# Neighbourhood attention: weighing with values stationary in four column tiles, and heads chosen by masked projection

## The chip, the cores and the metric

The kernel runs on one core of one Trainium2 chip. The metric is device time in microseconds of one execution, the median of a few runs. The core has five engines that work side by side: TensorE (matrix products; PE in the profile, its weight loads PEld), VectorE (DVE), ScalarE (ACT), GpSimd (POOL) and SyncE, whose queue (SPq) only issues transfers here. Each engine takes its own instructions in program order, and engines wait for each other with semaphores.

## The reference

A batch of 8 images with 128 channels of 56 x 56 pixels goes through two layers:

- Attention: `x + y`, where `y` is neighbourhood attention of the channel-normalized `x`. There are 16 heads of 8 channels. Each pixel attends to a 7 x 7 window of pixels (moved inwards at the borders), the logits get a learned bias by relative position, and then come softmax, the weighted sum of the window's values, and a 128 x 128 projection with a bias vector.
- A mixture of experts: each of the 25088 pixels is normalized and routed to 2 of 8 experts (128 to 512 to 128, ReLU), and the gated sum of the two is added.

The attention's core, as the reference writes it, for every offset `t` of the window:

```python
l = jnp.einsum('bhijd,bhijd->bhij', q, kac) + bias_i[:, :, bj][None]
attn = jax.nn.softmax(logits, axis=-1)
out = out + attn[..., t, None] * vac
y = out @ proj_w.T + proj_b
```

## The kernel before

**Tiling.** An image is cut into 7 pairs of strips, 56 pairs in all. A strip is 4 rows, cut into 14 tiles of 4 x 4 = 16 pixels (`NQ`). All 16 pixels of a tile look into one window of 10 x 10 = 100 keys (`NKEY`); a mask in the bias removes what lies outside each pixel's own 7 x 7. Two tiles are a unit, 7 units a strip, 14 units a pair (`UPP`). One unit has 4 blocks: 2 tiles by 2 halves of 8 heads, each with 8 heads x 16 pixels = 128 query rows and 100 keys.

**A unit's way.** TensorE makes the scores (line 513, bf16 and fp16 parts, the two halves of heads on two halves of the array's rows). VectorE adds the bias and finds the row maximum (line 681). ScalarE takes the exponential (line 1060). TensorE turns the four 128 x 100 blocks round (line 522), ScalarE evicts them as `pt` (line 1068). In `weigh` (line 536) TensorE multiplies: the turned probabilities of a block, 100 x 128, are the stationary operand, and 65 columns of the value window `vwin` stream through: 64 channels of eight heads and a column of ones, which gives the softmax sum. The result has 128 query rows, and each row holds the values of all eight heads of its half, of which one is its own.

**Choosing the head.** `sums` (line 692) takes the reciprocal of the four sums of each row, `own_head` (line 699) multiplies it into a 0/1 mask of the row's own head, and `pick` (line 709) multiplies the 256 values with that, into `om`. GpSimd's `split_l` (line 961) makes the low part of `om` for a product in two parts. Once a strip, `fold_heads` (line 549) multiplies with a matrix of identities, 14 tiles x 2 parts, which brings the result to channels x pixels; ScalarE evicts it (`o_evict`, line 1075); `proj` (line 494) multiplies with the projection's weights, and VectorE's `add_res` (line 717) adds the bias vector and the residual, loaded by the sync queue (`load_res`) and stored after it (`store_x1`).

**Order.** The order on each engine is written out by hand. Every engine's `body(I, J, par)` runs through 14 slots `m`. In a slot TensorE does scores of unit m, transposes of unit m - 3 (`L_T`), weighing of unit m - 4 (`L_V`), and then a step of other stages where the slot has one: the normalization and q, k, v of pair I = J + 3 (`A_STEPS`, slots 1, 3, 8, 9, 10, 12), the router of pair J - 2 (`R_STEPS`, slots 4, 5, 10), the fold (slots 13 and 6) and the projection (slots 1 and 8). VectorE does the bias of unit m, then reciprocal, own head and picking of unit m - 5 (`L_P`), then its steps. Scores have one buffer: those of the next unit wait for the bias of this one. The results of weighing have two (banks 4 and 5). The rows of values lie in DRAM with 129 elements a pixel (`VW`: 64 values, a one, 64 values), and the windows are loaded from there.

After the 56 pairs the routing tables are made, and the expert layer follows, with code of its own.

Of the kernel before, what the change touches and what calls it, by code (L numbers as in the profile page):

```python
# [33 lines left out]
TS = 4  # L34
KW = TS + KSZ - 1
NKEY = KW * KW
NQ = TS * TS
# [11 lines left out]
VW = 2 * 64 + 1  # L49
# [9 lines left out]
TURN = 128 + NQ + 8 + 128  # L59
# [17 lines left out]
L_T, L_V, L_P, L_H, L_F = 3, 4, 5, 6, 7  # L77
# [5 lines left out]
AVW = 66  # L83


def build(nc, x, qkv_w_t, rpb, proj_w_t, proj_b, w_router, w1, b1, w2, b2, cst, win, cst2, out):
# [9 lines left out]
    with ExitStack() as ctx:  # L96
# [21 lines left out]
        fold = cst_sb[:, 128:128 + NQ]  # L118
        own = cst_sb[:, 128 + NQ:128 + NQ + 8]
        avg = cst_sb[:, 128 + NQ + 8:TURN]  # L120
# [23 lines left out]
        def asb(name, shape, dt=FP32):  # L144
# [30 lines left out]
        rec = asb("rec", [128, 4])  # L175
        orec = asb("orec", [128, 4, 8])
        fold_b = asb("fold_b", [128, NQ], BF16)
        oml = asb("oml", [128, 2, UNITS, 4, 64], FP16)
        om = asb("om", [128, 2, UNITS, 4, 64])
        osb = asb("osb", [C, 2, STRIP])  # L180
# [33 lines left out]
        om_h = om[:].bitcast(BF16)[:, :, :, :, 1::2]  # L214
# [6 lines left out]
        ps_val = [bank[i][:, 0:4 * AVW].rearrange("p (a k) -> p a k", a=4)[:, :, 0:64] for i in (4, 5)]  # L221
        ps_sum = [bank[i][:, 64:64 + 2 * 2 * AVW].rearrange("p (t c) -> p t c", t=2)[:, :, 0:2] for i in (4, 5)]
        ps_own = [bank[i][:, 320:352].rearrange("p (k h) -> p k h", k=4) for i in (4, 5)]
# [4 lines left out]
            x_in mean_done xc_done sq_done sub_done th_done oml_done  # L228
            var_done ve_done root_done spread_done xn_done q_done q_h q_out k_done k_h k_out v_done v_out v_store q_exp0 q_exp1
            v_in0 v_in1 s_done max_done exp_done t_done av_done rec_done orec_done om_done  # L230
            o_done o_out proj_done proj_out bias_out near_in0 near_in1 xres_in0 xres_in1 x1_store0 x1_store1
# [4 lines left out]
        with nc.Block() as block:  # L236
# [34 lines left out]
            FOLD, EVICT, PROJECT = UNITS - 1 + L_F, UNITS + L_F, UNITS + L_F + 1  # L271
# [30 lines left out]
            def _(sp):  # L302
# [66 lines left out]
                def body(I, J, par):  # L369
# [63 lines left out]
            def _(pe):  # L433
# [3 lines left out]
                pe.wait_ge(s["zeroed"], 2)  # L437

# [86 lines left out]
                def weigh(J, m, par):  # L525
# [14 lines left out]
                def fold_heads(J, st):  # L540

                    pe.wait_ge(s["oml_done"], UPP * J + UNITS * (st + 1))
                    if not (isinstance(J, int) and J == 0 and st == 0):
                        pe.wait_ge(s["proj_out"], 2 * J + st)
                    if st == 0 and not early(J, 2):
                        pe.wait_ge(s["r_cap"], J)
                    for t in range(NTILE):
                        for n, part in enumerate((om_h, oml)):
                            mm = pe.matmul(ps_o[:, t * NQ:(t + 1) * NQ],
# [39 lines left out]
                def body(I, J, par):  # L589
                    if J is not None:  # L590
                        pe.wait_ge(s["k_out"], J + 2 if not isinstance(J, int) else min(J + 2, PAIRS))
                    for m in range(UPP):
# [12 lines left out]
                        if J is not None:  # L605
                            for d, step in ((FOLD, fold_heads), (PROJECT, proj)):
                                if strip_ends(J, m, par, d):
                                    step(*strip_ends(J, m, par, d))
# [876 lines left out]
```

## Time and profile before

| | |
|---|---|
| median of 3 runs | 2880.77 us (2880.51 to 2890.62) |
| the profiled execution's own time | 2888.97 us |
| its span, first to last instruction | 2887.1 us |
| TensorE busy: matmuls, weight loads | 2611.9 us (90%), 2177.2 us (75%) |
| VectorE busy | 2207.1 us (76%) |
| ScalarE busy | 2095.4 us (73%) |
| GpSimd busy | 1583.7 us (55%) |
| transfers | 377.36 MB, mean 131 GB/s |

The shares are means over stages with different limits. A matmul's duration in the profile holds the time that it needs to run through the array, so matmuls overlap in it; how far apart they start is the span of a row of several, less the duration of one, divided by their count less one. An fp32 matmul appears as two instructions, a bf16 one as one.

### The profile page before, as it was taken

To read this page: it belongs to the slowest core of one execution; us is meant where nothing else is said; L and a number is where in the kernel's file an instruction comes from. 1 tells how busy PE (TensorE), PEld (TensorE's weight loads), DVE (VectorE), ACT (ScalarE), POOL (GpSimd) and SP (SyncE) were. 2 spreads that over 40 slices of the span, in tenths; PEclk is the share of its full clock that TensorE was granted. 3 is DMA by queue.
4 is the path that set the end of the run, shared out by engine and by line. 5 is a ranking of instruction groups with operands and counts; after the bars stand their busy time and mean duration, and the time that the engine had idled before them with its cause. 6 is when DMAs were issued, how large, how long until landed. Compare 5 with 4: busy or idle time off the path is not lost. (4 is left out here: it accounts for less than half of the span.)

```text
span 2887.1 us, 100193 instructions
## 1 busy us (share of the span) xinstructions
PE 2611.9 (90%) x31450; PEld 2177.2 (75%) x31451; DVE 2207.1 (76%) x11775; ACT 2095.4 (73%) x5724; POOL 1583.7 (55%) x2025
## 2 busy tenths in 40 slices
PE   3789999999999999999999999999939999999733
PEld 2578888888888888888888888888826666677522
DVE  2458888888888888888888888888758888888656
ACT  0358888888888888888888888888837777777500
POOL 2025555555555555555555555556657777777700
PEclk9689999999999999999999999999969999999955
DMA  2476665666666566666656656666475445445398
GB/s 46 105 138 127 130 133 128 134 131 133 132 134 132 130 131 130 130 131 134 132 128 128 129 128 129 133 130 128 108 134 124 116 117 118 114 118 114 91 277 243
DMA packets 713929, 377.36 MB, mean 131 GB/s; under 512 B 422528, under 2 KB 669984, under 8 KB 713504
## 3 DMA queue, kind: packets, MB, share of 16 engines
q1 hardware_dynamic: 660704, 235.97, 44.0%
q10 hardware_dynamic: 24192, 81.67, 8.6%
q0 software_dynamic: 28608, 54.48, 6.3%
q8 instruction: 214, 3.51, 0.6%
q14 instruction: 211, 1.73, 0.2%
HBM read 233.43 MB, written 98.11 MB: 115 GB/s over the span
## 5 line engine op out<-in xcount | busy, mean ns | idle before, releaser
L1060 ACT ACTIVATE pr<-sc,nmx 128x100 f32<-128x100 f32 x3136 | 921.6, 370 | 49.7 <-DVE nmx L681 49.0
L961 POOL TENSOR_TENSOR oml<-om 128x256 f16<-128x256 f32 x784 | 479.9, 612 | 768.2 <-DVE om L709 759.5
L536 PE MATMUL bank<-vwin,pt 100*128 100x65 f32 x6272 | 802.3, 271 | 6.5 <-issue 6.2
L536 PEld LDWEIGHTS bank<-vwin,pt 100*128 100x128 f32 x6272 | 770.5, 194 | 11.6 <-issue 6.8
L681 DVE CUSTOM_DVE_ANT_0 sc<-bank,near 128x100 f32<-128x100 f32 x3136 | 633.6, 257 | 182.9 <-PE bank L513 165.1
L1068 ACT ACTIVATE pt<-bank 100x512 f32<-100x512 f32 x784 | 460.8, 588 | 177.1 <-PE bank L522 168.1
L1404 ACT ACTIVATE work<-bank,b_sb 128x512 f32<-128x512 f32 (+1 forms) x735 | 436.7, 700 | 167.5 <-PE bank L1280 165.7
L1386 POOL DMA_INDIRECT yrows<-ye,meta x420 | 449.7, 1071 | 154.6 <-issue 109.8
L522 PE MATMUL bank<-cst_sb,pr 128*100 128x128 f32 x3136 | 509.9, 286 | 0.0
L929 POOL DMA_INDIRECT xrows<-rows,idx x448 | 433.9, 969 | 114.8 <-issue 74.5
L513 PE MATMUL bank<-kimg,held 64*128 64x100 bf16 (+1 forms) x9408 | 382.6, 214 | 56.8 <-DVE nmx L681 53.6
L513 PEld LDWEIGHTS bank<-kimg,held 64*128 64x128 bf16 (+1 forms) x9408 | 254.0, 95 | 170.0 <-issue 78.1
L1331 DVE TENSOR_TENSOR work<-work 128x512 bf16<-128x512 f32 x420 | 290.2, 691 | 103.4 <-ACT work L1404 93.8
L522 PEld LDWEIGHTS bank<-cst_sb,pr 128*100 128x100 f32 x3136 | 312.3, 129 | 75.3 <-ACT pr L1060 0.3
L709 DVE TENSOR_TENSOR om<-bank,orec 128x256 f32<-128x256 f32 x784 | 332.4, 424 | 26.7
L1280 PE MATMUL bank<-xT,held 128*128 128x512 bf16 x1260 | 291.3, 381 | 49.6 <-DMA xT<-xrows 41.8
L1294 PEld LDWEIGHTS bank<-held,work 128*128 128x128 bf16 x5040 | 290.1, 98 | 24.9 <-issue 0.5
L1294 PE MATMUL bank<-held,work 128*128 x5040 | 298.4, 219 | 0.0
L681 DVE DVE_READ_ACCUMULATOR2_ANT nmx<- 128x1 f32 x3136 | 259.4, 83 | 1.4
L1280 PEld LDWEIGHTS bank<-xT,held 128*128 x1260 | 115.2, 98 | 190.7 <-issue 65.8
L699 DVE TENSOR_TENSOR orec<-bank,rec 128x32 f32<-128x32 f32 x784 | 150.1, 191 | 27.2
L1314 PE MATMUL bank<-cst_sb,ys 112*128 112x112 f32 x224 | 56.5, 407 | 102.7 <-DVE ys L1360 102.7
(132 smaller groups left out, 2990.8 us busy)
## 6 DMA issues: line engine op xcount, KB each, us to landing
vwin<-v_pix SPq DMA_DIRECT2D x1120, 60.5 KB
near<-bias_rows ACTq DMA_DIRECT2D x112, 600.0 KB, 4.8
work<-yrows SPq DMA_DIRECT2D x112, 224.0 KB, 3.9
held<-qring SPq DMA_DIRECT2D x896, 14.0 KB
v_pix<-vrow SPq DMA_DIRECT2D x56, 225.8 KB
xin<-in_x SPq DMA_DIRECT2D x56, 224.0 KB
xres<-in_x SPq DMA_DIRECT2D x112, 112.0 KB
x<-xres SPq DMA_DIRECT2D x112, 112.0 KB
```

Of the source, the lines that this page charges most:

```text
L513: mm = pe.matmul(ps_s[blk][:, t, :], q_, kh_[rows_], start=n == 0, stop=n == 2)
L522: mm = pe.transpose(ps_t[m % 2][0:NKEY, k * 128:(k + 1) * 128], pr[:, ring(m, par), k, :], ident)
L536: mm = pe.matmul(bank[4 + m % 2][:, at:at + 65], pt[:, m % 2, 2 * t + blk, :], vwin[:, st, 2 * u + t, 64 * blk:64 * blk + 65], start=True, ...
L681: i = v.tensor_tensor_reduce(out=sc[:, ring(m, par), k, :], in0=ps_s[k % 2][:, k // 2, :], in1=near[:, st, ct, k, :], scale=-1.0, scalar=- ...
L929: g.indirect_dma_start(out=xrows, out_offset=bass.IndirectOffsetOnAxis(ap=idx[:, par, j, n:n + 1], axis=0), in_=rowsi[:, par, j, n, :], in ...
L961: g.tensor_tensor(oml[:, st, u], om[:, st, u], om_h[:, st, u], ALU.subtract).then_inc(s["oml_done"], 1)
L1060: i = a.activation(pr[:, r, k, :], sc[:, r, k, :], ACT.Exp, bias=nmx[:, r, k:k + 1], scale=-1.0)
L1068: i = a.activation(pt[:, m % 2].rearrange("p a q -> p (a q)"), ps_t[m % 2][0:NKEY, :], ACT.Copy)
L1280: mm = pe.matmul(ps_h[f][:, :], a_[:, w], xT[:, r % XR, part, :], start=n == 0, stop=n == 2)
L1294: mm = pe.matmul(o[:, g * C:(g + 1) * C], a_[:, slot, tok], b_[:, w], start=f == 0 and g == 0 and n == 0, stop=f == FC - 1 and g == 3 and ...
L1386: g.indirect_dma_start(out=yrows, out_offset=bass.IndirectOffsetOnAxis(ap=meta[:, r, q, 1:2].bitcast(U32), axis=0), in_=ye[:, r % XR, q, : ...
L1404: j = a.activation(h[:, slot], ps_h[f][:, :], ACT.Relu, bias=b1_sb[:, bass.ds(e * FC + f, 1)])
```

## The change

The weighing is turned round. The values are now the stationary operand: of each tile four blocks of 32 channels (4 heads), 100 keys x 32 channels, each in a column tile of its own of the array (the output's partitions 32g to 32g + 31). The 64 probability columns of these four heads (4 heads x 16 pixels) stream. Afterwards a block of ones, 100 x 32, is stationary in each column tile, and 128 probability columns (both tiles) stream, so that the softmax sums stand on all 32 partitions. The output is channels x (tile, head of four, pixel): 128 x 128 for values, and the same for sums. VectorE takes the reciprocal of the 128 x 128 sums and multiplies, into `on`. In each group of 64 columns, a channel has its own head's values in one of four heads' columns. The projection chooses them: four matmuls per strip, each with the projection's weights where the rows of channels of other heads are zero (`proj_g`), summed in PSUM. The fold, its eviction, the split into two parts on GpSimd and the own-head product fall away; the projection stands in the slot where the fold stood. The rows of values in DRAM have 128 elements, evicted by ScalarE with one instruction instead of two, and the sync queue loads the first strip's residual ahead of the queries' copies.

```diff
-VW = 2 * 64 + 1
+VW = C
-L_T, L_V, L_P, L_H, L_F = 3, 4, 5, 6, 7
+L_T, L_V, L_P = 3, 4, 5
-            FOLD, EVICT, PROJECT = UNITS - 1 + L_F, UNITS + L_F, UNITS + L_F + 1
+            PROJECT = UNITS + L_P + 1
...
                     windows(J, 1, tail and J == PAIRS - 1)
+                    load_res(J, 0)
                     if more:
                         spread_q(J + 1, 1 - par)
                     if not early(J, 1):
                         store_x1(J - 1, 1)
-                    load_res(J, 0)
...
                 def proj(J, st):
-                    pe.wait_ge(s["o_out"], 2 * J + st + 1)
-                    pe.matmul(ps_o, proj_w_sb[:], osb[:, st], start=True, stop=True)\
-                        .then_inc(s["proj_done"], 1)
+                    pe.wait_ge(s["om_done"], UPP * J + UNITS * (st + 1))
+                    if not (isinstance(J, int) and J == 0 and st == 0):
+                        pe.wait_ge(s["proj_out"], 2 * J + st)
+                    if st == 0 and not early(J, 2):
+                        pe.wait_ge(s["r_cap"], J)
+                    for h in range(GH):
+                        mm = pe.matmul(ps_o.rearrange("p (r t c) -> p r t c", r=TS, c=TS), proj_g[:, h, :],
+                                       on[:, st, :, h, :].rearrange("p t (r c) -> p r t c", c=TS),
+                                       start=h == 0, stop=h == GH - 1)
+                    mm.then_inc(s["proj_done"], 1)
...
+                    keys = pt[:, m % 2].rearrange("k (t b) q -> k t (b q)", t=2)
+                    o = bank[4 + m % 2]
                     for t in range(2):
-                        for blk in range(2):
-                            at = (2 * t + blk) * AVW - blk
-                            mm = pe.matmul(bank[4 + m % 2][:, at:at + 65], pt[:, m % 2, 2 * t + blk, :],
-                                           vwin[:, st, 2 * u + t, 64 * blk:64 * blk + 65], start=True, stop=True)
+                        for g in range(4):
+                            mm = pe.matmul(o[32 * g:32 * g + 32, t * 64:t * 64 + 64], vwin[:, st, 2 * u + t, 32 * g:32 * g + 32],
+                                           keys[:, t, 64 * g:64 * g + 64], start=True, stop=True)
+                    for g in range(4):
+                        mm = pe.matmul(o[32 * g:32 * g + 32, 128:256].rearrange("p (t k) -> p t k", t=2), ones_k[:],
+                                       keys[:, :, 64 * g:64 * g + 64], start=True, stop=True)
                     mm.then_inc(s["av_done"], 1)
...
+                v.tensor_tensor(proj_g[:], proj_w_sb[:].unsqueeze(1).to_broadcast([C, GH, C]),
+                                own.unsqueeze(2).to_broadcast([C, GH, C]), ALU.mult).then_inc(s["split_w"], 1)
...
-                    v.reciprocal(rec[:].rearrange("p (t b) -> p t b", t=2), ps_sum[m % 2]).then_inc(s["rec_done"], 1)
+                    v.reciprocal(rec[:], ps_sum[m % 2]).then_inc(s["rec_done"], 1)
...
+                    v.tensor_tensor(on[:, st, 2 * u:2 * u + 2].rearrange("p t h q -> p (t h q)"), ps_val[m % 2], rec[:],
+                                    ALU.mult).then_inc(s["om_done"], 1)
...
-                    for blk in range(2):
-                        i = a.activation(vrow[:, :, 65 * blk:65 * blk + 64],
...
+                    a.activation(vrow[:].rearrange("p n c -> p (n c)"), ps_a[0:HALF, :], ACT.Copy).then_inc(s["v_out"], 1)
```

## Rows read from the trace of the kernel before

**Rows 1.** Two stretches: length, busy of PE, PEld, DVE, ACT, POOL; clock; DMA
```profile
195.00:2088.00 1893.00, 1854.11 (x23964) 1634.09 (x23963) 1555.44 (x10452) 1584.38 (x4787) 1062.27 (x1506) 1.00 0.62 129
2141.00:2887.00 746.00, 627.64 (x6524) 442.21 (x6524) 550.32 (x847) 436.65 (x735) 449.71 (x420) 0.89 0.57 144
```

**Rows 2.** Chain of waits, longest pieces: start, length, what; the first and the last
```profile
2141.36 3.73 DMA xT<-xrows
...
2874.71 3.43 DMA out<-oo
```

**Rows 3.** The projection's line: duration ns min/median/max, first and last start
```profile
L494 PE MATMUL bank<-osb,proj_w_sb x224: 352/353/740, 144.8 to 2088.5; 128*128 128x224 f32 x112
```

**Rows 4.** One pair, columns as in the first group
```profile
1002.29:1037.51 35.22, 34.51 (x447) 30.38 (x447) 28.99 (x195) 29.39 (x90) 19.82 (x29) 1.00 0.58 112
```

**Rows 5.** TensorE in order of time, two slots: start, length, line, what, count
```profile
1004.84 0.54 PE L494 MATMUL bank<-osb,proj_w_sb 128*128 128x224 f32 x2
1005.31 0.49 PE L513 MATMUL bank<-kimg,held 64*128 64x100 bf16 x12
1005.73 0.64 PE L522 MATMUL bank<-cst_sb,pr 128*100 128x128 f32 x4
1006.21 1.00 PE L536 MATMUL bank<-vwin,pt 100*128 100x65 f32 x8
1007.15 0.49 PE L513 MATMUL bank<-kimg,held 64*128 64x100 bf16 x12
...
1008.05 1.00 PE L536 MATMUL bank<-vwin,pt 100*128 100x65 f32 x8
1008.89 0.90 PE L461 MATMUL bank<-cst_sb,sq 128*112 128x1 f32 x8
```

**Rows 6.** The same later in the pair: a wait, and the fold's first matmul
```profile
1030.39 0.49 PE L513 MATMUL bank<-kimg,held 64*128 64x100 bf16 x12 [0.71 <-DVE nmx L681]
...
1034.90 0.17 PE L549 MATMUL bank<-fold_b,om 128*128 128x16 bf16 x1
...
1035.69 0.47 PE L513 MATMUL bank<-kimg,held 64*128 64x100 bf16 x12
```

**Rows 7.** Groups by line and shape: busy, mean ns, idle before, releaser
```profile
L536 PE MATMUL bank<-vwin,pt 100*128 100x65 f32 x6272 | 802.3, 271 | 6.5 <-issue 6.2
...
L681 DVE CUSTOM_DVE_ANT_0 sc<-bank,near 128x100 f32<-128x100 f32 x3136 | 633.6, 257 | 182.9 <-PE bank L513 165.1 <-DMA near<-bias_rows 10.0 <-issue 3.0
...
L513 PE MATMUL bank<-kimg,held 64*128 64x100 bf16 x6272 | 382.6, 215 | 56.8 <-DVE nmx L681 53.6 <-issue 2.5
...
L461 PE MATMUL bank<-cst_sb,sq 128*112 128x1 f32 x448 | 53.1, 240 | 4.0 <-ACT sq L1006 4.0
```

**Rows 8.** The same view, VectorE's operations around the weighing, and small ones
```profile
L709 DVE TENSOR_TENSOR om<-bank,orec 128x256 f32<-128x256 f32 x784 | 332.4, 424 | 26.7
...
L699 DVE TENSOR_TENSOR orec<-bank,rec 128x32 f32<-128x32 f32 x784 | 150.1, 191 | 27.2
L692 DVE RECIPROCAL rec<-bank 128x4 f32<-128x4 f32 x784 | 139.4, 178 | 1.1 <-PE bank L536 0.6
...
L776 DVE RECIPROCAL rows<-eg 112x4 f32<-112x4 f32 x56 | 10.0, 179 | 9.2 <-ACT eg L1111 4.3
...
L758 DVE TENSOR_TENSOR gapr<-gap,rs 112x4 f32<-112x4 f32 x56 | 8.5, 152 | 4.2 <-POOL rs L915 4.2
```

**Rows 9.** The same view, what leaves GpSimd and ScalarE
```profile
L961 POOL TENSOR_TENSOR oml<-om 128x256 f16<-128x256 f32 x784 | 479.9, 612 | 768.2 <-DVE om L709 759.5
...
L1075 ACT ACTIVATE osb<-bank 128x224 f32<-128x224 f32 x112 | 39.1, 349 | 0.5 <-PE bank L549 0.5
...
L1032 ACT ACTIVATE vrow<-bank 112x256 f32<-112x256 f32 x112 | 37.0, 383 | 49.1 <-PE bank L487 49.1
```

**Rows 10.** The sync queue's waits: for what, us in total, times, longest
```profile
SPq L360 <- DVE xres L717: 270.5, 56, 10.8
...
SPq L356 <- DMA x<-xres: 0.8, 1, 0.8
```

More of the change, by code:

```diff
@@ L117, in build @@
         ident = cst_sb[:, 0:128]
-        fold = cst_sb[:, 128:128 + NQ]
-        own = cst_sb[:, 128 + NQ:128 + NQ + 8]
-        avg = cst_sb[:, 128 + NQ + 8:TURN]
+        own = cst_sb[:, 128:128 + GH]
+        avg = cst_sb[:, 128 + GH:TURN]
         proj_w_sb = sb("proj_w_sb", [C, C])
@@ L532, in weigh @@
                         pe.wait_ge(s["om_done"], n - 1)
+                    keys = pt[:, m % 2].rearrange("k (t b) q -> k t (b q)", t=2)
+                    o = bank[4 + m % 2]
                     for t in range(2):
-                        for blk in range(2):
-                            at = (2 * t + blk) * AVW - blk
-                            mm = pe.matmul(bank[4 + m % 2][:, at:at + 65], pt[:, m % 2, 2 * t + blk, :],
-                                           vwin[:, st, 2 * u + t, 64 * blk:64 * blk + 65], start=True, stop=True)
-                    mm.then_inc(s["av_done"], 1)
[L540 to L549, printed above, removed]
-                                           part[:, st, t // 2, 2 * (t % 2):2 * (t % 2) + 2, :].rearrange("p b c -> p (b c)"),
-                                           fold_b[:], start=n == 0, stop=n == 1)
-                    mm.then_inc(s["o_done"], 1)
+                        for g in range(4):
[4 more added lines that the diff above has]
+                                       keys[:, :, 64 * g:64 * g + 64], start=True, stop=True)
+                    mm.then_inc(s["av_done"], 1)
                 def r_turn(Q, par):
@@ L605, in body @@
                         if J is not None:
-                            for d, step in ((FOLD, fold_heads), (PROJECT, proj)):
-                                if strip_ends(J, m, par, d):
-                                    step(*strip_ends(J, m, par, d))
+                            if strip_ends(J, m, par, PROJECT):
+                                proj(*strip_ends(J, m, par, PROJECT))
                 pairs(pe, body)
-                for m in range(L_F + 2):
+                for m in range(PROJECT - UNITS + 1):
                     for d, step in ((L_T, transposes), (L_V, weigh)):
@@ L613, in _ @@
                             step(*back(PAIRS, m, PAIRS % 2, d))
-                    for d, step in ((FOLD, fold_heads), (PROJECT, proj)):
-                        if strip_ends(PAIRS, m, PAIRS % 2, d):
-                            step(*strip_ends(PAIRS, m, PAIRS % 2, d))
+                    if strip_ends(PAIRS, m, PAIRS % 2, PROJECT):
+                        proj(*strip_ends(PAIRS, m, PAIRS % 2, PROJECT))
                 for Q in (PAIRS - 2, PAIRS - 1):
@@ L630, in _ @@
                 v.wait_ge(s["cst_in"], 16)
-                v.tensor_copy(fold_b[:], fold)
-                for i in range(2):
-                    v.tensor_copy(ps_own[i], own.unsqueeze(1).to_broadcast([128, 4, 8]))
+                v.wait_ge(s["w_in"], 48)
+                v.tensor_tensor(proj_g[:], proj_w_sb[:].unsqueeze(1).to_broadcast([C, GH, C]),
+                                own.unsqueeze(2).to_broadcast([C, GH, C]), ALU.mult).then_inc(s["split_w"], 1)
                 v.wait_ge(s["c_small"], 32)
@@ L811, in body @@
                             if old:
-                                own_head(*old)
-                                pick(*old)
+                                divide(*old)
                         if I is not None and m in A_STEPS:
@@ L826, in _ @@
                 pairs(v, body)
-                for m in range(L_F + 2):
+                for m in range(PROJECT - UNITS + 1):
                     if m < L_P:
@@ L979, in _ @@
                 pairs(g, body)
-                for m in range(L_H):
-                    split_l(*back(PAIRS, m, PAIRS % 2, L_H))
                 places_ = sorted(SCATTERS)
@@ L1143, in _ @@
                 pairs(a, body)
-                for m in range(L_F + 2):
+                for m in range(PROJECT - UNITS + 1):
                     if m < L_T:
@@ L1420, in constants @@
     ident = np.eye(128)
-    fold = (p[:, None] % NQ == np.arange(NQ)).astype(np.float32)
-    own = (p[:, None] // NQ == np.arange(8)).astype(np.float32)
+    own = (p[:, None] // HD % GH == np.arange(GH)).astype(np.float32)
     avg = np.full((128, 128), 1.0 / C)
     turn = (p[:, None] // NQ == p // NQ) & (p[:, None] % NQ == NQ - 1 - p % NQ)
-    cst = np.concatenate([ident, fold, own, avg, turn], 1).astype(np.float32)
+    cst = np.concatenate([ident, own, avg, turn], 1).astype(np.float32)
     win = np.full((TS, TS, 3, 3, KW, KW), MASKED, np.float32)
```

76 lines of the change are left out of this document (20 added, 56 removed).

## The prediction

> **What bounds the kernel now.** Read first the table of stretches [rows 1]. The span has two large parts. From 195 to 2088 us the attention pairs run, with TensorE busy 98% of the time at a granted clock of 1.00 (the 2.4 GHz level); from 2141 us on the expert layer runs. Next the chain of waits [rows 2]: its first piece starts at 2141.36 us and its last lies at 2874.71 us, so it speaks of the expert layer alone, which the change does not touch. I hold those 746 us constant and argue about the attention pairs. Third, the projection's matmuls [rows 3]: 224 instructions, two to a strip, so 112 strips in 56 pairs, from 144.8 to 2088.5 us; (2088.5 - 144.8) / 111 x 2 gives 35.0 us a pair. Fourth, one whole pair [rows 4]: of 35.22 us TensorE is busy 34.51, ScalarE 29.39, VectorE 28.99, GpSimd 19.82. TensorE's only large wait in it is 0.71 us for VectorE [rows 6], and 34.51 + 0.71 = 35.22. So TensorE is the bound, and what it gains or loses per pair is passed on one for one. VectorE's largest wait is for TensorE (165.1 us in all), GpSimd's is for VectorE (759.5 us) [rows 7, 9]: these engines have slack.
>
> **TensorE, weighing: what goes.** A slot (one unit of two tiles) is scores, transposes, weighing, then perhaps a step of another stage. Scores start at 1005.31, transposes at 1005.73, weighing at 1006.21, the next scores at 1007.15 [rows 5]. The four fp32 matmuls appear as 8 instructions, two passes each; they take 1.00 us with a mean of 0.27, so they start (1.00 - 0.27) / 7 = 0.104 us apart. What paces them is the weight load: a pass streams only 65 columns. How fast a pass streams is seen in the projection, 224 columns, two passes, 0.54 us with 0.353 each: 0.187 us apart, two cycles of 2.4 GHz per column. 65 columns are then 0.054 us, and 0.104 is the load of 128 fp32 columns; the variance step, loads of 112 columns against streams of one, shows the same with (0.90 - 0.24) / 7 = 0.094 us [rows 5, 7].
>
> **What comes.** Eight value matmuls of 64 columns and four ones matmuls of 128 columns, all with 32-column weights, so 24 passes and 24 loads. By the load rate above 32 columns are about 0.027 us, 0.65 us for all 24: no longer the pace. By the stream rate a value pass is 0.053 us and a ones pass 0.107 us; one after another that is 16 x 0.053 + 8 x 0.107 = 1.71 us, against 0.78 us now (7 x 0.104 + 0.054). What decides is how far the four column tiles run side by side. No row of before shows column tiles; the nearest are row tiles. The scores' 12 matmuls alternate between two halves of the rows and start (0.49 - 0.215) / 11 = 0.025 us apart though 100 columns at one cycle are 0.042 us [rows 5, 7]: two do run at once. So the bounds of the body are 1.71 us (no overlap) and 24 x 0.025 = 0.60 us (overlap until that spacing is all that is left). I take a value between, for this reason: the scores get their overlap because neighbours in program order lie on different tiles, while here the two passes of one fp32 matmul are neighbours on the same tile (the projection's two passes start a full stream apart). The second pass must wait for the first; the next tile's first pass can start beside the second, and then the same again. So a value matmul costs about one pass, 0.055 us, and a ones matmul 0.109: 8 x 0.055 + 4 x 0.109 + 0.107 for the last pass = 0.98 us. That is two tiles at a time, not four, and 0.20 us more than now.
>
> The row shows only that overlap stops where neighbours share a tile. The Trainium skill, TensorE: Matmul & The Clock Gate, section Part 3: Packing small matmuls, says that matmuls start and end strictly in program order and only weight loads move ahead; by that no later tile may overtake a waiting second pass, and the body stays at 0.98 us; without it the four tiles would fill up and it would be the 0.60.
>
> **Change of tiling.** Scores' last matmul ends its stream at about 1005.31 + 11 x 0.025 + 0.042 = 1005.63 and transposes start at 1005.73: 0.10 us. Weighing's last pass ends at 1006.21 + 0.73 + 0.054 = 1006.99 and scores start at 1007.15: 0.15 us. Between steps of the full array there is 0.06 (1008.83 to 1008.89) [rows 5]. I read 0.10 to 0.15 us as the price of changing the array's tiling; now it is paid twice a slot, afterwards three times. Into weighing: today the 0.11 us load hides the last transpose's stream; afterwards stream 0.107 + change 0.10 + load 0.03, so +0.13 us. Out of weighing: as now in the 4 slots where scores follow (0, 2, 7, 11), +0.10 in the 10 where another full-array step follows. A slot grows by 0.20 + 0.13 = 0.33 us, or 0.43: 4 x 0.33 + 10 x 0.43 = 5.6 us a pair. With no price for the change of tiling it would be 14 x 0.20 = 2.8.
>
> **Fold and projection.** The fold (28 matmuls from 1034.90, scores at 1035.69) frees 0.79 us a strip, the projection (1004.84 to 1005.31) 0.47 [rows 5, 6]. In their place stand four projections of eight passes, 8 x 0.187 + 0.10 = 1.60 us. Per pair 2 x (1.60 - 1.26) = +0.7 us.
>
> **VectorE.** Out go reciprocal, own-head product and picking, 0.178 + 0.191 + 0.424 = 0.79 us a slot [rows 8]. In come a reciprocal and a product of 128 elements from PSUM. The product: from 32 elements at 191 ns to 256 at 424 is 1.04 ns an element, so 0.29 us. The reciprocal has been seen on 4 elements only, 179 ns where a product of 4 takes 152 [rows 8]. If the 27 ns are a fixed cost, 128 elements take 0.29 + 0.03 = 0.32 us; if they are a slower element, 6.75 ns each, 0.29 + 128 x 0.00675 = 1.15 us. I take 1.15, since a start cost should not hang on the operation so much. VectorE's pair is then 28.99 - 14 x 0.79 + 14 x 1.44 = 38.1 us (26.5 by the other end). The Trainium skill, VectorE: DVE Perf Modes, section First, the fixed hardware budget, says that reciprocal is divided out with a repeat count of 8; if that is eight cycles an element, 128 elements at the page's 0.96 GHz are an estimated 1.07 us of streaming, and the slot would be 0.1 us longer; the trace of before does not show it.
>
> **The rest.** ScalarE loses two evictions of 0.349 us a pair, and its two value copies of 0.383 become one of twice the size; GpSimd loses 14 x 0.612 us [rows 9]. Both have slack, so nothing comes back. The projection moves from two slots after the fold to the fold's place, where VectorE's result of the strip's last unit is two slots old; the residual's add follows it, and scores of the next slot stand behind the projection in any case. The division's wait for a free `on` is for a projection six slots back: nothing. On the sync queue the residual load stands ahead of the 16 query copies; its own wait is for a store issued before it, 0.8 us in all today, while the queue sits 270.5 us waiting for the adds [rows 10], and the copies are wanted a pair later: nothing. The rows of v shrink from 129 to 128 elements; no wait of TensorE ends with a transfer there: nothing. Setup swaps two small copies for one product of 512 columns (about 0.7 us).
>
> **Sum.** TensorE 34.51 + 5.6 + 0.7 = 40.8 us a pair; VectorE at 38.1 stays just below, so the wait stays at about 0.7. 56 x 6.3 = 353 us on the profiled execution's own 2888.97: 3242. The median of the runs lies 8 us below it: 3234, said as 3230.
>
> **Rivals.** (1) *Four tiles at once.* For it: the scores overlap as far as their tiles allow. The Trainium skill, TensorEngine Tiling (Array Packing), section Theoretical Speedup, promises up to 4 times for 32 columns. The body is then 0.60 us and TensorE 40.8 - 14 x 0.38 = 35.5; VectorE with 38.1 and about 1 us of waits becomes the bound, 39.1: +3.9 x 56 = 218, 3100 us. (2) *No overlap of column tiles.* Against it: row tiles overlap. Body 1.71, TensorE 40.8 + 14 x 0.73 = 51.0: +16.5 x 56 = 922, 3800 us. (3) *Faster side: four tiles at once and a reciprocal at stream rate.* VectorE falls to 26.5 and TensorE decides alone: 35.5 with the 0.13 and 0.10 us changes of tiling paid, 32.7 without. It wins once these changes cost under half of what I read, and gives -2.0 to +0.9 us a pair, 2770 to 2930 us. Against it: both ends must hold. (4) *VectorE's reciprocal is nearer 1.4 us*, with TensorE as forecast: 41.6 us a pair and about 42.5 with waits, 3290 us.
>
> **How the numbers follow.** Forecast with (4) 0.62, own range 3140 to 3330; (1) 0.18; (2) 0.13; (3) 0.07. The range 3080 to 3400 leaves out (2) and (3). Half a per cent, 14 us, is about what a measurement of this kernel can tell from no change. Faster by more: 0.05, within: 0.02, both from (3); slower: 0.93.
>
> **What would show it.** Right: pairs of about 41 us; weighing's 24 passes spread over about 0.98 us, starting in twos; a gap of 0.1 us or more before them; projection 1.5 us; a reciprocal near 1.15 us. Wrong: passes four at a time at 0.025 us, or TensorE waiting for VectorE by several us a pair (1); passes 0.053 us apart throughout (2); a reciprocal near 0.3 us together with the first (3).

## The result, and the profile after

| | before | after |
|---|---|---|
| median of 4 runs each, side by side | 2882.36 us (2880.51 to 2890.62) | 2934.08 us (2932.66 to 2938.49) |
| the profiled execution's own time | 2888.97 us | 2934.89 us |
| TensorE busy, first stretch | 98% | 92% |
| VectorE busy, first stretch | 82% | 93% |

The ratio is 1.018 (95% interval 1.015 to 1.020): slower, as forecast, but by 52 us where the forecast had 350. 2934 lies far below the range's 3080.

First the two stretches, columns as in [rows 1]: length, busy of PE, PEld, DVE, ACT, POOL; clock; DMA.

```profile
195.00:2088.00 1893.00, 1747.83 (x32420) 1236.74 (x32419) 1761.54 (x9341) 1504.84 (x4463) 586.49 (x726) 1.00 0.57 126
2193.00:2933.00 740.00, 606.13 (x6420) 442.32 (x6524) 552.09 (x847) 436.77 (x735) 447.89 (x420) 0.89 0.58 146
```

No engine is at its limit: TensorE 1747.83 and VectorE 1761.54 of 1893 us. The projection's line answers to [rows 3]: duration, first and last start.

```profile
L496 PE MATMUL bank<-on,proj_g x896: 352/353/739, 121.0 to 2142.9; 128*128 128x224 f32 x180
```

A projection has eight passes now, so 896 are 112 strips. (2142.9 - 121.0) / 111 x 2 = 36.4 us a pair, against 35.0. The same two numbers divide the result: the first projection comes 23.8 us earlier than before, the last 54.4 later, so the pairs cost 78.2 us; from the last projection to the end the execution is 8.5 us shorter; 78.2 - 23.8 - 8.5 = 45.9, the difference of the two profiled executions.

TensorE in order of time, as in [rows 5] and [rows 6]: start, length, line, what, count, and in brackets the idle time before it.

```profile
1007.10 0.47 PE L517 MATMUL bank<-kimg,held 64*128 64x100 bf16 x12
1007.50 0.64 PE L526 MATMUL bank<-cst_sb,pr 128*100 128x128 f32 x4
1008.07 0.43 PE L541 MATMUL bank<-pt,vwin 100*32 100x64 f32 x16
1008.32 0.40 PE L544 MATMUL bank<-pt,ones_k 100*32 100x128 f32 x8
1008.65 0.49 PE L517 MATMUL bank<-kimg,held 64*128 64x100 bf16 x12
1009.07 0.64 PE L526 MATMUL bank<-cst_sb,pr 128*100 128x128 f32 x4
1009.90 0.43 PE L541 MATMUL bank<-pt,vwin 100*32 100x64 f32 x16 [0.19 <-DVE on L693]
1010.12 0.43 PE L544 MATMUL bank<-pt,ones_k 100*32 100x128 f32 x8
1010.48 1.02 PE L453 MATMUL bank<-xin,cst_sb 128*128 128x448 f32 x2
...
1015.00 0.95 PE L458 MATMUL bank<-cst_sb,sq 128*112 128x1 f32 x8
...
1022.04 1.78 PE L496 MATMUL bank<-on,proj_g 128*128 128x224 f32 x8
1023.75 0.47 PE L517 MATMUL bank<-kimg,held 64*128 64x100 bf16 x12
...
1036.97 0.49 PE L517 MATMUL bank<-kimg,held 64*128 64x100 bf16 x12 [0.74 <-DVE nmx L673]
```

The whole weighing, from its first value pass to the next step, takes 0.58 us (1008.07 to 1008.65, 1009.90 to 1010.48); it took 0.94 and 0.84 [rows 5]. The variance step behind a weighing lasts 0.95 us (line 458), and lasted 0.90 [rows 5]. And TensorE now waits for VectorE in many slots, by 0.2 us for the product `on`, by 0.74 for the bias.

The groups by shape (busy, mean ns, idle before, releaser), answering to [rows 7] and [rows 8]:

```profile
L684 DVE RECIPROCAL rec<-bank 128x128 f32<-128x128 f32 x784 | 747.0, 953 | 0.7
L673 DVE CUSTOM_DVE_ANT_0 sc<-bank,near 128x100 f32<-128x100 f32 x3136 | 630.1, 257 | 68.8 <-PE bank L517 35.3 <-DMA near<-bias_rows 10.3 <-issue 3.3
L517 PE MATMUL bank<-kimg,held 64*128 64x100 bf16 x6272 | 382.7, 215 | 81.5 <-DVE nmx L673 74.0 <-issue 6.6
L541 PE MATMUL bank<-pt,vwin 100*32 100x64 f32 x12544 | 339.9, 225 | 80.8 <-DVE on L693 60.8 <-ACT pt L1033 17.5 <-DMA vwin<-v_pix 2.1
L693 DVE TENSOR_TENSOR on<-bank,rec 128x128 f32<-128x128 f32 x784 | 228.6, 292 | 27.0
```

VectorE's wait for scores has fallen from 165.1 to 35.3 us, TensorE's for the bias has risen, and one for the product has come.

### The profile page after: what moved, and what is told of

It is laid out like the page before. It is cut to its first block and busy times, and to the rows that moved or that the text cites. A ratio compares the mean times of both kernels' runs of the same rounds, so it can differ in the third digit from the quotient of the medians.

```text
span 2933.1 us, 117619 instructions
## 1 busy us (share of the span) xinstructions
PE 2535.9 (86%) x41426; PEld 1803.2 (61%) x41531; DVE 2494.3 (85%) x10989; ACT 2073.7 (71%) x5556; POOL 1105.6 (38%) x1241
## 5 line engine op out<-in xcount | busy, mean ns | idle before, releaser
L684 DVE RECIPROCAL rec<-bank 128x128 f32<-128x128 f32 x784 | 747.0, 953 | 0.7
L673 DVE CUSTOM_DVE_ANT_0 sc<-bank,near 128x100 f32<-128x100 f32 x3136 | 630.1, 257 | 68.8 <-PE bank L517 35.3
L541 PE MATMUL bank<-pt,vwin 100*32 100x64 f32 x12544 | 339.9, 225 | 80.8 <-DVE on L693 60.8
L541 PEld LDWEIGHTS bank<-pt,vwin 100*32 100x32 f32 x12544 | 220.9, 109 | 239.2 <-issue 205.7
L1233 PE MATMUL bank<-xT,held 128*128 128x512 bf16 x1156 | 268.2, 381 | 70.6 <-DMA xT<-xrows 42.0
L544 PE MATMUL bank<-pt,ones_k 100*32 100x128 f32 x6272 | 325.4, 274 | 0.0
L693 DVE TENSOR_TENSOR on<-bank,rec 128x128 f32<-128x128 f32 x784 | 228.6, 292 | 27.0
L896 POOL TENSOR_TENSOR rs<-ve,powc 112x4 f32<-112x4 f32 x56 | 57.9, 1034 | 409.0 <-ACT nm L1048 409.0
```

The costliest lines, as they stand in the source:

```text
L541: mm = pe.matmul(o[32 * g:32 * g + 32, t * 64:t * 64 + 64], vwin[:, st, 2 * u + t, 32 * g:32 * g + 32], keys[:, t, 64 * g:64 * g + 64], st ...
L673: i = v.tensor_tensor_reduce(out=sc[:, ring(m, par), k, :], in0=ps_s[k % 2][:, k // 2, :], in1=near[:, st, ct, k, :], scale=-1.0, scalar=- ...
L684: v.reciprocal(rec[:], ps_sum[m % 2]).then_inc(s["rec_done"], 1)
L1233: mm = pe.matmul(ps_h[f][:, :], a_[:, w], xT[:, r % XR, part, :], start=n == 0, stop=n == 2)
```

## Experiments

Times of one kernel stand against the kernel before in the same group of runs. A pair's length is the median distance between the first scores of successive pairs: 35.2 us before, 36.5 after. In the expectations of the first group (tile_major, no_division, one_projection, own_sums) theory A, where it is named, is that VectorE is the bound now.

**Four tiles at once?** Two runs ask what lets the passes overlap. The first reorders the value matmuls, so that four passes in a row lie on one tile:

```diff
-                    for t in range(2):
-                        for g in range(4):
+                    for g in range(4):
+                        for t in range(2):
```

> The changed kernel with the two loops of the value matmuls swapped: both tiles' matmuls of one column tile follow each other, so four passes on the same column tile stand in a row. Theory C, passes wait in program order and the trace's groups of four come from the order in which they are issued: then the 16 value passes spread from 0.22 us between first and start of the sums to 0.5 us or more (3 steps of 0.053 inside a column tile, four column tiles, with overlap only at their borders: about 13 x 0.053 = 0.69). Rival D, each column tile takes its own passes whatever stands between: the passes stay at four per 0.056 us and nothing changes. The time follows only if TensorE's pair (33.0 us of work now) grows past VectorE's: by C +14 x 0.45 = 6 us a pair, 39 us a pair and about 3080 us; by D 2934.

Measured: 2944.9 us (one run), 36.6 us a pair. The 16 value passes take the same 0.25 us (1001.03 - 1000.78):

```profile
1000.78 0.45 PE L541 MATMUL bank<-pt,vwin 100*32 100x64 f32 x16
1001.03 0.42 PE L544 MATMUL bank<-pt,ones_k 100*32 100x128 f32 x8
```

Neighbours on one tile don't hold up the other tiles, as rival D has it. The second run puts all value matmuls on one tile:

```diff
-  mm = pe.matmul(o[32 * g:32 * g + 32, t * 64:t * 64 + 64], vwin...
+  mm = pe.matmul(o[0:32, t * 64:t * 64 + 64], vwin...
```

> As the changed kernel, but all eight value matmuls of a unit write to column tile 0 (partitions 0 to 31), so the values of the other three groups of channels are left out; instructions, loads and streams are the same in number and size. Theory D (the passes run side by side only because they lie on four different column tiles): the 16 value passes start 0.053 us apart, as the projection's rate gives for 64 columns, so the value group takes 0.85 us instead of 0.25; TensorE 33.25 + 14 x 0.6 = 41.7 us, pair about 43 us, 3300 us. Rival E (what was predicted: neighbours in program order, the two passes of one matmul, are what limits): two passes per 0.11 us here and in the changed kernel alike, so no more than 0.1 us a unit is added, 36.5 to 38 us a pair, 2935 to 3020 us.

Measured: 3254.23 us (one run), 42.4 us a pair. TensorE in order of time:

```profile
1104.14 1.02 PE L541 MATMUL bank<-pt,vwin 100*32 100x64 f32 x15
1104.95 0.31 PE L544 MATMUL bank<-pt,ones_k 100*32 100x128 f32 x3
1105.01 0.22 PE L541 MATMUL bank<-pt,vwin 100*32 100x64 f32 x1
1105.06 0.38 PE L544 MATMUL bank<-pt,ones_k 100*32 100x128 f32 x5
1105.37 1.78 PE L496 MATMUL bank<-on,proj_g 128*128 128x224 f32 x8
```

Fifteen passes start (1.02 - 0.22) / 14 = 0.057 us apart; the value group takes 1105.06 - 1104.14 = 0.92 us against 0.25. Theory D holds, rival E falls. The rows show more: three ones passes, of the other tiles, start at 1104.95, before the last value pass at 1105.01, which stands ahead of them in the program. A tile that is free doesn't wait for one that is not.

**Which engine bounds the pair?** Three runs relieve one engine, the other, and both.

```diff
-  v.reciprocal(rec[:], ps_sum[m % 2]).then_inc(s["rec_done"], 1)
+  v.tensor_copy(rec[:], ps_sum[m % 2]).then_inc(s["rec_done"], 1)
```

> The changed kernel, with VectorE's reciprocal of 128 x 128 sums replaced by a plain copy of them (the division is left out, so the attention's output is not the reference's). Theory A, VectorE's reciprocal is the bound after the change: the copy takes about 0.29 us instead of 0.953, VectorE's pair falls by 14 x 0.66 = 9.3 us to about 27, TensorE decides with 33.0 us of work and 0.7 of waits, so a pair of about 33.8 us instead of 36.5 and 2934 - 56 x 2.7 = 2783 us, ratio to the kernel before 0.965. Rival B, TensorE is still the bound (changes of tiling, four projections): 2934 +- 10 us, pairs stay at 36.5.

Measured: 2859.11 us, ratio 0.989 (0.985 to 0.993), 35.0 us a pair. The copy takes 0.286 us where the reciprocal took 0.953, so VectorE is relieved by 14 x 0.667 = 9.3 us a pair, and the pair gives back 1.5.

```diff
-                    for h in range(GH):
+                    for h in range(1):
...
```

> The changed kernel with one masked projection per strip instead of four (three quarters of the heads are left out). TensorE loses 2 x 3 x 0.37 = 2.2 us of work a pair, nothing else changes. Theory A (VectorE bound): the pair stays within 0.3 us of 36.5, the time within 20 us of 2934. Rival B (TensorE bound): the pair falls to 34.3 us, 2934 - 125 = 2810 us.

Measured: 2893.09 us (one run), 35.65 us a pair. TensorE in order of time, at the projection:

```profile
1003.74 0.65 PE L496 MATMUL bank<-on,proj_g 128*128 128x224 f32 x2
1004.31 0.47 PE L517 MATMUL bank<-kimg,held 64*128 64x100 bf16 x12
```

TensorE is relieved by 2 x (1.71 - 0.57) = 2.3 us, and the pair gives back 0.85. Neither "VectorE alone" nor "TensorE alone" fits: VectorE alone would give nothing here, TensorE alone nothing there. Both edits together:

> Leaves out the division (a copy stands in the reciprocal's place) and three of the four masked projections. Theory A (after the change TensorE with about 33.25 us of work and VectorE with 35.3 share the bound, and the slot's chain adds about 1.7 us of waits): TensorE has 33.25 - 2 x 1.24 = 30.8 us, VectorE 26, so a pair takes 32.5 us and the run about 2935 - 56 x 4.0 = 2710 us. Rival B (a fixed cycle scores -> bias -> exp -> transposes sets the pair, not the engines' sums): no shorter than no_division alone, 34.9 us a pair, 2850 us.

Measured: 2740.11 us (one run), 32.8 us a pair. The projection's line in the three runs, in the order in which they stand here:

```profile
L496 PE MATMUL bank<-on,proj_g x896: 352/353/458, 120.3 to 2058.5; 128*128 128x224 f32 x180
...
L496 PE MATMUL bank<-on,proj_g x224: 352/405/457, 120.9 to 2097.5; 128*128 128x224 f32 x112
...
L496 PE MATMUL bank<-on,proj_g x224: 352/457/742, 119.9 to 1946.6; 128*128 128x224 f32 x112
```

By these rows, reckoned as above, a pair takes 34.9, 35.6 and 32.9 us, where the changed kernel's row gave 36.4. By the distances of first scores both edits give back 3.7 us, more than 1.5 + 0.85: each engine, relieved alone, runs into the other. B's 34.9 falls.

**A shorter reciprocal by masked sums.** Four masked ones blocks per tile make the sum of each channel's own head alone, so 32 reciprocals do instead of 128:

```diff
-                    for g in range(4):
-                        mm = pe.matmul(o[32 * g:32 * g + 32, 128:256]..., ones_k[:],
-                                       keys[:, :, 64 * g:64 * g + 64], start=True, stop=True)
+                    for h in range(GH):
+                        for g in range(4):
+                            at = 64 * g + NQ * h
+                            mm = pe.matmul(o[32 * g:32 * g + 32, 128:128 + 2 * NQ]..., ones_k[:, h, :],
+                                           keys[:, :, at:at + NQ], start=h == 0, stop=h == GH - 1)
```

> The changed kernel with the sums chosen on TensorE: the block of ones becomes four blocks that are one only in the 8 channels of one head, and four accumulated matmuls of 32 columns per column tile (16 instead of 4 a unit) leave on each channel the sum of its own head, 128 x 32 instead of 128 x 128. The reciprocal is then of 32 elements. From 953 ns for 128 elements and 178 for 4, 6.25 ns an element, so 0.35 us. Theory A (VectorE's reciprocal is the bound): VectorE's pair falls by 14 x 0.6 = 8.4 us, TensorE decides; its sums take eight groups of four passes instead of two: between 8 x 0.028 (stream) and 8 x 0.056 us (spacing seen for groups of 64 columns) against 0.22 now, so TensorE's pair is 33.1 to 36.2 us and the time 2760 to 2930 us. Rival B (TensorE is the bound already): 2934 or up to 150 us more.

Measured: 2994.28 us, ratio 1.035 (1.030 to 1.039), 37.1 us a pair: outside A's range and within B's. Its groups by shape:

```profile
L546 PE MATMUL bank<-pt,ones_k 100*32 100x32 f32 x25088 | 397.0, 199 | 35.0 <-issue 33.6
...
L690 DVE RECIPROCAL rec<-bank 128x32 f32<-128x32 f32 x784 | 276.4, 353 | 1.9 <-PE bank L546 1.4
```

The reciprocal falls to 353 ns and the time rises. The ones group becomes 32 passes of 32 columns and takes 0.41 us where 8 of 128 took 0.33. The same with one head's block only, so with the changed kernel's number of instructions:

> As own_sums, but only one of the four masked ones blocks is multiplied, and it is all ones, so three heads' sums are left out; the number of TensorE's instructions is that of the changed kernel, the reciprocal is that of 32 elements. Theory A (own_sums was slow because of its 24 additional small TensorE instructions a unit): VectorE 35.3 - 14 x 0.6 = 26.9, TensorE loses most of a ones group's second half, 33.25 - 14 x 0.15 = 31.1, pair 32.5 to 33.5 us, 2720 to 2760 us. Rival B (the short reciprocal or the broadcast product disturbs the slot): pair stays near 37 us, 2940 to 2990.

Measured: 2806.65 us (one run), 34.0 us a pair, between A's 32.5 to 33.5 and B's 37, nearer A: B falls. The ones group takes 0.17 us here, so the 24 more passes are 14 x 0.24 = 3.4 us a pair, and the pair differs by 3.1: their plain length accounts for it. By no_division's 35.0 and 14 x 0.08 own_sums should come to 36.1, 1.0 less than measured. Part of that is TensorE's clock: by the trace's clock records it falls to 0.50 eleven times between 200 and 1860 us (twice in no_division), for 61 us in all, and the pairs without such a spell take 36.6 us. The other 0.5 us stay open.

**The shorter start.** Scores start at 73.7 us, before at 83.0. In the kernel before, GpSimd's padding work waited for VectorE's memset of the ones column, which stood behind two large memsets; that memset is gone with the change. The wait (for what, us in total, times, longest):

```profile
POOL pad L899 <- DVE vrow L626: 9.6, 1, 9.6
```

The memset moved ahead in the kernel before:

```diff
+                v.memset(vrow[:, :, 64:65], 1.0).then_inc(s["pad_zero"], 1)
                 v.memset(qexp[:, 0]...
                 v.memset(qexp[:, 1]...
-                v.memset(vrow[:, :, 64:65], 1.0).then_inc(s["pad_zero"], 1)
```

> The kernel before, with VectorE's memset of the ones column of the value rows moved ahead of its two large memsets, so that GpSimd's padding work no longer waits for them. Theory A (the changed kernel's shorter prologue comes from this wait alone): first scores at 74 instead of 83 us, the whole run 9 us shorter, ratio 0.997. Rival B (the prologue's gain hangs on something else of the change): first scores at 83 us, ratio 1.000.

Measured: 2878.07 us, ratio 0.998 (0.995 to 1.002), which holds both A's 0.997 and B's 1.000. The scores' line (first and last start):

```profile
L513 PE MATMUL bank<-kimg,held x9408: 202/212/281, 73.8 to 2077.3; 64*128 64x100 bf16 x196
```

and the stretch in which the profiled execution lost the gain, columns as above:

```profile
160.00:215.00 55.00, 50.40 (x386) 45.39 (x387) 21.82 (x149) 21.27 (x65) 9.59 (x15) 0.50 0.46 83
```

The first scores come at 73.8, as A has it. But in this execution the gain is lost: the granted clock in 160 to 215 us is 0.50, the 1.2 GHz level, where the kernel before shows 0.81 and the changed one 0.94, after waits of TensorE between 150 and 186 us in all three; the fourth pair starts at 227.8 us (225.7 before, 203.9 after the change). From 73 to 230 us the mean clock is 0.68, against 0.79 before and 0.89 after the change. So this wait explains 9 us of the 23.8; that the rest hangs on the clock of the first pairs, and on the projection that stands two slots earlier, fits these numbers and was not tested.

**A version for both bounds.** The runs above say what must go: the long reciprocal and the four projections, without more work for TensorE. First try: VectorE copies values and sums to SBUF, GpSimd selects the own head, and a strip has one division and one projection with the full weights.

```diff
+  v.tensor_copy(raw..., bank[4 + m % 2][:, 0:4 * GH * NQ])
+  g.tensor_tensor(msk[:], raw[:, m % 2], own..., ALU.mult)
+  g.tensor_tensor(hlf[:], msk[:, :, 0:2], msk[:, :, 2:4], ALU.add)
+  g.tensor_tensor(sel..., two[:, :, :, 0, :], two[:, :, :, 1, :], ALU.add)
...
+  v.reciprocal(rec[:], sel[:, st, 1]...)
+  v.tensor_tensor(on[:, st]..., sel[:, st, 0]..., rec[:], ALU.mult)
```

> A version meant to beat both: VectorE only copies the 256 columns of values and sums to SBUF (0.42 us); GpSimd multiplies them with the 0/1 mask of the own head and adds the four heads in two steps; once a strip VectorE takes the reciprocal of 224 sums (153 + 224 x 6.25 ns = 1.55 us) and multiplies (0.4 us); one projection with the full weights instead of four masked ones. Theory A (both engines share the bound, and relieving both pays): VectorE 35.3 - 14 x 1.245 + 14 x 0.42 + 2 x 1.95 = 27.7 us a pair, TensorE 33.25 - 2 x 1.24 = 30.8, GpSimd 11.3 + 14 x 1.2 = 28, pair 32.5 to 33 us with 1.7 to 2.2 us of waits, 2710 to 2740 us. Rival B (GpSimd's three operations take much longer than the 0.61 us of its 256-column product suggests, or slow VectorE by sharing SBUF): GpSimd becomes the bound, pair 36 us or more, 2900 us.

Measured: 2904.06 us, ratio 1.006 (1.002 to 1.010), 35.4 us a pair: near B in time. GpSimd's three operations take 1.41 us a unit, where A had 1.2, but GpSimd is busy 86% and not the bound that B makes of it. TensorE shows where the time went:

```profile
1005.49 0.43 PE L541 MATMUL bank<-pt,vwin 100*32 100x64 f32 x16 [0.52 <-DVE raw L681]
...
1008.60 0.79 PE L497 MATMUL bank<-on,proj_w_sb 128*128 128x224 f32 x2 [1.39 <-DVE on L692]
```

It waits for `raw`, which has two buffers and itself waits 1.07 us for GpSimd's `msk` there, and 1.39 us for the strip's division. And its clock falls: by the clock records to 0.50 in 22 spells between 200 and 1860 us. Pairs with a spell take 36.6 us, pairs without 34.7. Mended: the mask is multiplied in where VectorE reads PSUM, the reciprocal is cut in two, the projection moved.

```diff
+  v.tensor_tensor(msk[:, ring(m, par)], bank[4 + m % 2]..., own..., ALU.mult)
...
+  v.reciprocal(rec[:, 0:8 * NQ], sel[:, st, 1, 0:8]...)      # a slot of its own
+  v.reciprocal(rec[:, 8 * NQ:], sel[:, st, 1, 8:]...)
```

> own_on_gpsimd mended: VectorE multiplies with the own-head mask as it reads values and sums from PSUM (256 columns, 0.424 us as picking took before), so GpSimd has only the two additions (0.461 + 0.324 us); four buffers between them instead of two; the reciprocal comes in two pieces of 128 and 96 elements in different slots; the projection one slot later. Theory A (own_on_gpsimd lost its gain to GpSimd's length and to TensorE's waits of 1.3 to 1.9 us a strip for the normalized values): VectorE 17.9 + 14 x 0.424 + 2 x (0.953 + 0.753 + 0.39) = 28.0 us a pair, TensorE 30.8, GpSimd 11.3 + 14 x 0.785 = 22.3, so the pair comes to that of both_relieved, which has the same TensorE work: 32.8 to 33.3 us, 2740 to 2770 us, ratio to before about 0.955. Rival B (GpSimd's own traffic holds VectorE up): as own_on_gpsimd, 35.5 us a pair, 2890 us.

Measured: 2838.02 us, ratio 0.981 (0.977 to 0.986), 34.7 us a pair: faster than both kernels, but 68 us above A's upper end. TensorE and VectorE in one slot of a pair:

```profile
1550.09 0.62 DVE L655 TENSOR_TENSOR kimg<-bank,kimg 128x448 f16<-128x448 f32 x1 [1.35 <-ACT kimg L1020]
1550.63 0.94 DVE L688 RECIPROCAL rec<-sel 128x128 f32<-128x128 f32 x1
...
1550.31 0.40 PE L543 MATMUL bank<-pt,ones_k 100*32 100x128 f32 x8
1552.30 0.49 PE L516 MATMUL bank<-kimg,held 64*128 64x100 bf16 x12 [1.59 <-DVE nmx L669]
...
1556.47 1.01 PE L525 MATMUL bank<-cst_sb,pr 128*100 128x128 f32 x4
```

and its stretches there (the clock is the third number from the end):

```profile
1549.00:1551.00 2.00, 1.71 (x43) 1.14 (x41) 0.91 (x2) 2.00 (x7) 0.59 (x2) 1.00 0.17 19
1551.00:1552.00 1.00, 0.00 (x0) 0.00 (x0) 1.00 (x8) 1.00 (x3) 0.00 (x0) 1.00 0.56 160
1552.00:1554.00 2.00, 1.70 (x41) 1.23 (x41) 1.90 (x17) 1.85 (x6) 1.11 (x3) 0.96 0.30 78
1554.00:1557.00 3.00, 3.00 (x23) 2.59 (x24) 0.74 (x6) 1.04 (x4) 2.83 (x6) 0.50 0.65 146
```

TensorE waits 1.59 us for the bias, since the reciprocal stands behind VectorE's own wait for ScalarE; within 2 us of its end the clock goes to 0.50 for some 3 us, and transposes take 1.01 us instead of 0.64. Of the 180 stretches of 10 us from 200 to 2000 us, 47 show a mean clock under 0.98; in the changed kernel 1 of them does. Those are stretches, and a spell can lie in two. By the single records there are 47 waits of 1.58 to 1.60 us from 200 to 1860 us, one a pair, and in 31 of them the clock falls to 0.50 between 0.3 us before their end and 1.6 us behind it. A pair with a spell takes 34.9 us, one without 33.8. One line moved:

```diff
+                            invert(*strip_ends(J, m, par, INVERT))
                         if I is not None and m in LATE_STEPS:
                             LATE_STEPS[m](I)
-                            invert(*strip_ends(J, m, par, INVERT))
```

> own_masked with one line moved: the first piece of the reciprocal stands ahead of VectorE's kimg step in slots 3 and 10 and not behind it, where it fills the 1.35 us in which VectorE waits for ScalarE. Theory A (in own_masked the reciprocal behind that step delayed the bias by 0.94 us, TensorE then waited 1.59 us for it, and right after this wait its clock went to 0.50 for some 3 us, about 45 times in 1800 us): the wait falls to about 0.65 us, the spells at 0.50 go, 33 us a pair, 2740 to 2770 us, ratio to before 0.955. Rival B (the spells at half clock come from the load of the other engines and not from that wait): the spells stay, 2790 to 2810 us.

Measured: 2745.82 us, ratio to the kernel before 0.947 (0.943 to 0.951), 32.8 us a pair. Its long stretch:

```profile
195.00:1900.00 1705.00, 1605.33 (x31838) 1117.91 (x31839) 1406.89 (x8937) 1489.18 (x4465) 1161.55 (x2182) 1.00 0.60 140
```

The clock is back at 1.00: from 200 to 1859 us there is no spell and no such wait. The first long wait, 1.76 us from 1859.7 us on, where the last pairs begin, has a spell behind it again. So A holds and rival B falls: of the 1.9 us a pair that the moved line gives, 1.0 is the wait (33.8 to 32.8), and the rest goes with the clock. TensorE is busy 94% with VectorE at 83, ScalarE at 87 and GpSimd at 68: this is the version that beats both. The three operations per unit that stand for choosing the head, by shape:

```profile
L951 POOL TENSOR_TENSOR hlf<-msk 128x128 f32<-128x128 f32 x784 | 367.5, 469 | 419.5 <-DVE msk L680 405.8 <-issue 1.4
...
L680 DVE TENSOR_TENSOR msk<-bank,cst_sb 128x256 f32<-128x256 f32 x784 | 328.7, 419 | 0.9 <-PE bank L543 0.6
L957 POOL TENSOR_TENSOR sel<-hlf 128x64 f32<-128x64 f32 x784 | 253.5, 323 | 61.5
```

VectorE's product of 256 columns takes what picking took [rows 8], beside GpSimd's additions of 0.47 and 0.32 us, so rival B of own_masked is out as the main cause. A small effect of this kind fits the rows: three operations of the router, once a pair from SBUF to SBUF, are slower in the kernels in which GpSimd has work for every unit. The first of them, `hot`, before the change, after it and here:

```profile
L749 DVE TENSOR_TENSOR hot<-tab,atf 112x64 bf16<-112x64 f32 x56 | 36.3, 648 | 1.9
...
L732 DVE TENSOR_TENSOR hot<-tab,atf 112x64 bf16<-112x64 f32 x56 | 12.6, 225 | 1.9
...
L735 DVE TENSOR_TENSOR hot<-tab,atf 112x64 bf16<-112x64 f32 x56 | 27.6, 492 | 1.9
```

With `hots` and `rows` that is 1.37, 0.57 and 1.18 us a pair. That GpSimd is the reason was not tested.

## Why the prediction was right or wrong

**What was read right.** TensorE, busy 98%, was read as the bound before; no run changes its work alone in that kernel. The change adds projections and a long reciprocal and brings VectorE close to TensorE. The projection takes 1.71 us where 1.60 was worked out (the list of signs in the prediction says 1.5), so per pair +0.9 instead of +0.7 us. The change of tiling into weighing costs 1008.07 - 1007.50 = 0.57 us instead of 0.48 [rows 5], +0.09 where +0.13 was taken. The product takes 0.292 us (0.29).

**The step that failed** is the body of weighing: "That is two tiles at a time, not four". It measures 0.98 us in the forecast and about 0.48 in the trace: the weighing's 0.58 less the 0.10 to the next step. The premise, that the second pass of a matmul holds up whatever comes after it in the program, came from the projection's two passes, which show only that they wait for each other on one tile. Tile_major and same_tile show that each tile takes its own passes in turn: one tile 0.92 us, four tiles 0.25 us. Even the lower bound, 24 x 0.025 = 0.60, was too high, because the scores' spacing was no floor: by the single records of the changed kernel's trace, passes of four different tiles start 6 to 7 ns apart.

The Trainium skill, TensorE: Matmul & The Clock Gate, Part 3: Packing small matmuls, has matmuls start strictly in program order; the trace of same_tile differs, with ones passes at 1104.95 ahead of an earlier-written value pass at 1105.01. The Trainium skill, TensorEngine Tiling (Array Packing), Theoretical Speedup, has up to 4 times for 32 columns; here 0.92 / 0.25 is 3.7.

**The price of leaving weighing** was roughly right. From the first ones pass to the next step it is 0.33 to 0.36 us, whether scores or a full-array step follow (one step a pair that waits for VectorE left aside); less the 0.13 to 0.16 to the last pass's start and its 0.107 us of stream, that leaves about 0.10 us, where the forecast had 0.15 and 0.16. The ten slots in which a full-array step follows do come out worse than the four by 0.10, as forecast: a slot changes by 0.09 + (0.58 - 0.94) = -0.27 us where scores follow and by 0.09 + (0.58 - 0.84) = -0.17 elsewhere. What the forecast doesn't have is that the step behind gets longer too: 0.95 us instead of 0.90 for the variance step, 0.57 for a single projection (in one_projection) instead of 0.47 [rows 5]. By the smaller of the two, 8 x 0.05 us a pair lie outside the projections. The sum is 4 x -0.27 + 10 x -0.17 + 0.4 = -2.4 us a pair, where +5.6 stood. That is 8.0 us a pair, 450 us a run. With the projection TensorE comes to 34.51 - 2.4 + 0.9 = 33.0 us, and not 40.8.

**The reciprocal** was mis-sized: 953 ns, not 1150. With 4 elements at 178 [rows 8], 32 at 353 and 128 at 953 it is 153 ns and 6.25 ns an element, so of the two ends that were weighed the one per element is right (6.75 had been read), and a fixed cost is there beside it. (The Trainium skill, VectorE: DVE Perf Modes, First, the fixed hardware budget, has a repeat count of 8, from which the prediction estimated 1.07 us of streaming; the trace has less, 128 x 6.25 ns = 0.80 us.) VectorE's pair is then 28.99 - 14 x 0.79 + 14 x 1.245 = 35.4 us. The trace has it busy less: 1761.54 / 1893 x 36.4 = 33.9. Of the missing 1.5 us, 0.8 are the router's three operations, 0.57 us a pair now and 1.37 before; the forecast left the rest of VectorE's work as it was.

**Which rival came.** Rival 1: four tiles at once, VectorE ahead of TensorE. It had a chance of 0.18. With the reciprocal as measured its own formula gives 35.4 + 1 of waits = 36.4 us, which is what the projection's row gives after the change, but that agreement is luck: VectorE is busy 1.5 us less and waits as much more. It called VectorE the bound with TensorE at 35.5; in truth TensorE's 33.0 us and VectorE's 33.9 hold each other up: no_division, one_projection and both_relieved give back 1.5, 0.85 and 3.7 us. The waits in the rows above name where the engines meet, the one buffer of the scores and the two of weighing; that more buffers would help was not tried.

**What was not in the sum at all.** Setup was put down as 0.7 us more; the first projection comes 23.8 us earlier, of which 9 us are GpSimd's wait for the ones column. Of the 8.5 us after the last projection some 6 lie in the expert layer, 746 us in [rows 1] and 740 above, which the forecast held constant and whose code is the same; why is open.

## What to carry to other kernels

Column tiles of 32 fill side by side even where neighbours in the program share a tile; count the passes of one tile, not those of the program. Where two engines are near the same length and hand each other work through one or two buffers, relieving either gave a part only here, and both together more than the sum. A long instruction belongs where its engine waits anyway: behind that wait it cost its length (1.0 us a pair) and, with TensorE's clock, 1.1 more in each pair in which the clock fell.

## What the runs showed of the hardware

- Value passes of 32-column tiles, 64 fp32 columns each, start 6 to 7 ns apart on different tiles in the changed kernel, 13 to 14 in tile_major, and 56 to 57 on one tile (same_tile). A pass may start before one that stands ahead of it in the program, if that one's tile is busy.
- Behind 32-column tiles the next full-array fp32 step lasts longer: 0.95 us instead of 0.90, or 0.57 instead of 0.47, beside a gap of about 0.10 us.
- A reciprocal from PSUM costs 153 ns and 6.25 ns an element (178, 353 and 953 ns for 4, 32 and 128), six times the 1.04 ns of a product. Choosing the own head first, so that a pair divides 2 x 224 elements instead of 14 x 128, was worth its price on VectorE and GpSimd (own_masked_early); choosing on TensorE was not (own_sums).
- A wait of TensorE of 1.59 us, once a pair, was followed by some 3 us at half clock in 31 of 47 pairs, as in the rows above. With one line moved and the number of instructions unchanged, the waits and the spells went.
